# Output projection and feed-forward joined into one stage, with the sums moved into the layer before

## Chip, cores and metric

The kernel runs on one core of a Trainium2 chip. The metric is device time in microseconds of one execution, the median of several runs. TensorE is called PE, VectorE DVE, ScalarE ACT, GpSimd POOL, and SyncE SP; SP issues most DMA transfers.

## What is computed

A transformer-like block on a graph of 1250 nodes with 1024 features. Everything is normalised, then a two-layer graph network (GraphSAGE) and a linear attention are added to the input, then a quantised feed-forward part with a depthwise convolution is added to that. Cut to what matters here:

```python
xn = layernorm(x)
h = relu(xn @ W_self0 + mean_of_neighbours(xn) @ W_neigh0 + b0)
graph = h @ W_self1 + mean_of_neighbours(h) @ W_neigh1 + b1      # second layer
att = linear_attention(xn) @ w_out + b_out                       # output projection
x1 = x + graph + att
n = layernorm(x1)
q = clip(round(n * s), -128, 127) / s        # s = 127 / max|n| of the row
h = silu(conv3(q @ ternary(w1).T, conv_w) + conv_b)   # 512 wide, along the nodes
out = x1 + quantised(h) @ ternary(w2).T
```

Products in fp32 accuracy are made of three matmuls on split operands (hi x hi, lo x hi, hi x lo); the splits are a cast on ACT (hi) and a subtraction on DVE (lo). The feed-forward products use bf16 codes and are one matmul each.

## The kernel before

The nodes are ten tiles of 125 rows (`NT`, `M`). The program is a sequence of stages, each with its own semaphores and a barrier behind it: `stage_nodes`, `stage_sage0`, `stage_attention`, `stage_sage1` (the second graph layer), `stage_mix` (output projection, sum, normalisation, codes) and `stage_ffn` (feed-forward). Within a stage every engine has its own program, whose order is written out by hand; engines meet by semaphores alone. An engine that waits holds up all that stands behind it in its program.

`stage_sage1` goes over four panels of 256 output columns. For each panel PE first makes the ten neighbour products (`ps_p`, line 132 to 134), then, tile by tile, the product with the self weights (`ps_s`) and the aggregation with the adjacency (`ps_a`, lines 1669 and 1671). ACT scales the aggregate into `mean` (L1608), DVE adds `ps_s` into `mid` (L1636), SP stores it to DRAM (L1583). The neighbour weights of the first panel (`next_raw`) are there before the stage begins; ACT casts them (L1595), DVE makes their low half (L1620), and PE's first product waits for that. SP issues the self weights (L1568) and then the adjacency in five pairs of tiles.

`stage_mix` begins with the load of the four panels of `w_out` (L1729) and of the operands `o_hi`, `o_lo` (L1732, L1733), then the two biases (L1746), then `mid` and `x` of the first tiles. ACT and DVE split the weights panel by panel (L1784, L1809). POOL adds the biases once (L1771) and then, per tile, x and the bias to `mid` (L1776, L1778). PE makes two half products of 512 columns a tile, 24 matmuls each; DVE adds them to `mid` (L1826), takes statistics, normalises, finds the largest absolute value, scales, rounds and clips (L1829 to L1853); PE turns the codes (L1871) and ACT keeps them in `qT` (L1792). x1 goes to DRAM and is read again in the next stage.

`stage_ffn` makes the first dense product for all nodes (L1970), four chunks of 128 hidden units, each scaled by DVE (L2082), convolved by ACT and DVE (L2029, L2089, L2091) and put through SiLU (L2017). Then, tile by tile: PE turns the result (L1980), DVE finds the scale (L2104 to L2109), ACT scales (L2037), DVE rounds and clips (L2115, L2116), PE turns the codes (L1987), ACT keeps them (L2049), PE makes the second dense product (L1996), DVE and ACT take its halves (L2122, L2043), POOL adds x1 to the second half (L2062), and SP stores the tile.

## Time and profile before

| | us |
|---|---|
| median of 3 runs | 1602.73 (1600.1 to 1603.12) |
| profiled execution | 1598.6 |
| its span, first to last instruction | 1596.7 |
| PE busy | 1444.0 (90%) |
| DVE busy | 797.5 (50%) |
| ACT busy | 549.3 (34%) |
| POOL busy | 260.2 (16%) |
| mean granted clock of PE, share of full speed | 0.966 |

The profile is of one execution of the program. The span is the time from its first to its last instruction; busy shares are means over stages that have different limits. Times inside the profile count from the start of the span: the second graph layer runs from 1031 to 1360, the output projection from 1363 to 1518, the feed-forward from 1519 to the end.

### The profile page before, as it was taken

To read this page: it belongs to the slowest core of one execution; us is meant where nothing else is said; L and a number is where in the kernel's file an instruction comes from. 1 tells how busy PE (TensorE), PEld (TensorE's weight loads), DVE (VectorE), ACT (ScalarE), POOL (GpSimd) and SP (SyncE) were. 2 spreads that over 40 slices of the span, in tenths; PEclk is the share of its full clock that TensorE was granted. 3 is DMA by queue.
4 is the path that set the end of the run, shared out by engine and by line. 5 is a ranking of instruction groups with operands and counts; after the bars stand their busy time and mean duration, and the time that the engine had idled before them with its cause. 6 is when DMAs were issued, how large, how long until landed. Compare 5 with 4: busy or idle time off the path is not lost. (4 is left out here: it accounts for less than half of the span.)

```text
span 1596.7 us, 25363 instructions
## 1 busy us (share of the span) xinstructions
PE 1444.0 (90%) x9720; PEld 1347.9 (84%) x9720; DVE 797.5 (50%) x1517; ACT 549.3 (34%) x1241; POOL 260.2 (16%) x301
## 2 busy tenths in 40 slices
PE   5899899999998899999999999499999999589766
PEld 4688899999997798988988988399999999467543
DVE  7667333031412477777777777520202010289866
ACT  2358512121311364564664655420202010200143
POOL 0011000000000234334334323200000000144203
PEclk9999999999999899999999999799999999799979
DMA  8231443231413502202202203690101000888454
GB/s 224 35 90 33 147 124 102 69 104 60 136 42 104 138 8 75 62 27 76 62 27 76 63 14 124 232 200 27 59 26 59 26 7 26 259 229 209 132 129 130
DMA packets 142255, 150.51 MB, mean 94 GB/s; under 512 B 42645, under 2 KB 125605, under 8 KB 141779
## 3 DMA queue, kind: packets, MB, share of 16 engines
q1 hardware_dynamic: 140400, 144.11, 31.8%
q0 software_dynamic: 1760, 5.12, 1.2%
q8 instruction: 61, 1.00, 0.3%
q14 instruction: 34, 0.28, 0.1%
HBM read 99.89 MB, written 49.31 MB: 93 GB/s over the span
## 5 line engine op out<-in xcount | busy, mean ns | idle before, releaser
L1209 ACT ACTIVATE att_feat<-att_ps_z,att_neg_max 125x256 f32<-125x256 f32 x320 | 130.6, 479 | 186.7 <-DVE att_neg_max L1313 171.9
L1313 DVE TENSOR_REDUCE att_neg_max<-att_ps_z 125x2 f32<-125x512 f32 x160 | 103.3, 679 | 12.3 <-PE att_ps_z L1429 10.8
L132 PE MATMUL sage_ps_p<-sage_wn_hi,turned_hi 128*125 128x256 f32 x320 | 90.6, 283 | 17.6 <-DVE sage_wn_lo L1620 17.6
L1636 DVE TENSOR_TENSOR sage_mid<-sage_ps_s,sage_mean 125x256 f32<-125x256 f32 x40 | 17.0, 425 | 176.4 <-ACT sage_mean L1608 174.9
L1669 PE MATMUL sage_ps_a<-sage_p_hi,sage_adj 125*125 125x256 f32 x400 | 96.4, 281 | 0.0
L1671 PE MATMUL sage_ps_a<-sage_p_lo,sage_adj 125*125 125x256 f32 x400 | 96.3, 281 | 0.0
L132 PE MATMUL sage_ps_p<-graph_wide_hi,turned_hi 128*125 128x256 f32 x320 | 90.8, 284 | 4.7 <-PEq L92 2.8
L1318 DVE TENSOR_TENSOR att_k_lo<-att_feat,att_k_hi 125x512 fp32r<-125x512 f32 x80 | 64.9, 825 | 57.0 <-POOL att_k_hi L1164 57.0
L133 PE MATMUL sage_ps_p<-graph_wide_lo,turned_hi 128*125 128x256 f32 x320 | 90.4, 282 | 0.0
L133 PE MATMUL sage_ps_p<-sage_wn_lo,turned_hi 128*125 128x256 f32 x320 | 90.4, 282 | 0.0
L134 PE MATMUL sage_ps_p<-graph_wide_hi,turned_lo 128*125 128x256 f32 x320 | 90.2, 282 | 0.0
L134 PE MATMUL sage_ps_p<-sage_wn_hi,turned_lo 128*125 128x256 f32 x320 | 90.2, 282 | 0.0
L132 PE MATMUL sage_ps_s<-sage_ws_hi,turned_hi 128*125 128x256 f32 x320 | 90.0, 281 | 0.0
L134 PE MATMUL sage_ps_s<-sage_ws_hi,turned_lo 128*125 128x256 f32 x320 | 89.9, 281 | 0.0
L133 PE MATMUL sage_ps_s<-sage_ws_lo,turned_hi 128*125 128x256 f32 x320 | 89.8, 281 | 0.0
L132 PE MATMUL mix_ps_x<-mix_w_hi,mix_o_hi 128*125 128x512 f32 x160 | 66.3, 414 | 24.7 <-DVE mix_w_lo L1809 19.3
L1414 PE MATMUL att_ps_g<-turned_hi,att_wk_hi 128*128 128x418 f32 (+1 forms) x192 | 72.3, 376 | 15.8 <-DVE att_wk_lo L1302 15.8
L990 PE MATMUL sage_ps_n<-graph_adj,sage_p_lo 125*128 125x418 f32 (+1 forms) x240 | 84.5, 352 | 0.0
L988 PE MATMUL sage_ps_n<-graph_adj,sage_p_hi 125*128 125x418 f32 (+1 forms) x240 | 84.4, 352 | 0.0
L1608 ACT ACTIVATE sage_mean<-sage_ps_a,all_inv_col 125x256 f32<-125x256 f32 x40 | 18.9, 473 | 179.8 <-PE sage_ps_a L1671 179.8
L132 PEld LDWEIGHTS sage_ps_p<-sage_wn_hi,turned_hi 128*125 128x125 f32 x320 | 60.1, 188 | 17.8 <-issue 17.8
L1671 PEld LDWEIGHTS sage_ps_a<-sage_p_lo,sage_adj 125*125 125x125 f32 x400 | 74.3, 186 | 0.0
(273 smaller groups left out, 4444.5 us busy)
## 6 DMA issues: line engine op xcount, KB each, us to landing
sage_raw_f<-in_L_ffn_w SPq DMA_DIRECT2D x16, 512.0 KB, 4.0
adj_dram<-graph_adj SPq DMA_DIRECT2D x1, 5468.8 KB
sage_adj<-adj_dram SPq DMA_DIRECT2D x5, 1093.8 KB
att_raw_v<-v SPq DMA_DIRECT2D x8, 625.0 KB
oT_hi<-att_att_hi SPq DMA_DIRECT2D x40, 125.0 KB, 1.8
oT_lo<-att_att_lo SPq DMA_DIRECT2D x40, 125.0 KB, 1.9
turned_hi<-hT_hi SPq DMA_DIRECT2D x8, 625.0 KB
turned_lo<-hT_lo SPq DMA_DIRECT2D x8, 625.0 KB
```

The source lines that it names most:

```text
L132: pe.matmul(out, lh, rh, start=first, stop=False)
L133: pe.matmul(out, lh, rl, start=False, stop=False)
L134: last = pe.matmul(out, ll, rh, start=False, stop=final)
L988: pe.matmul(ps_n[t][:, 0:WIDTH[t]], p_hi[0:M, a, at], adj[0:M, a, cols(t)], start=(a == 0), stop=False)
L990: last = pe.matmul(ps_n[t][:, 0:WIDTH[t]], p_lo[0:M, a, at], adj[0:M, a, cols(t)], start=False, stop=(a == NT - 1))
L1209: last = nc.scalar.activation(feat[0:M, t % 2, h * NF:(h + 1) * NF], ps_z[t % 2][0:M, h * NF:(h + 1) * NF], ACT.Exp, bias=neg_max[0:M, t % ...
L1313: nc.vector.tensor_reduce(neg_max[0:M, t % 2, :], ps_z[t % 2][0:M, :].rearrange("p (h f) -> p h f", h=2), AX_X, ALU.max, negate=True).then ...
L1318: nc.vector.tensor_tensor(k_lo[0:M, t % 2, :], feat[0:M, t % 2, :], k_hi[0:M, t % 2, :].bitcast(F32), ALU.subtract).then_inc(k_ready, 1)
L1414: pe.matmul(out, w_hi[n][:, k, :], xT_hi[:, k, cols(t)], start=(k == 0), stop=False)
L1608: nc.scalar.activation(mean[0:M, t % 2, :], ps_a[t % 2][0:M, 0:PW], ACT.Copy, scale=inv_col[0:M, t:t + 1]).then_inc(mean_ready, 1)
L1669: pe.matmul(ps_a[t % 2][0:M, 0:PW], adj[0:M, a, tile(t)], p_hi[0:M, a, :], start=(a == 0), stop=False)
L1671: last = pe.matmul(ps_a[t % 2][0:M, 0:PW], adj[0:M, a, tile(t)], p_lo[0:M, a, :], start=False, stop=(a == NT - 1))
```

## The change

`stage_mix` and `stage_ffn` become one stage, `stage_tail`. PE's program goes through the tiles and places the feed-forward of tiles t-3 and t-2 between the half products of tile t; DVE's and ACT's programs are interleaved in the same way. x1 stays in SBUF (`mid` is loaded into it, and the product is added in place), the scaling to codes moves from DVE to ACT (`quant`), and the result is stored from x1 by POOL's queue. The loops over pairs are written out.

`stage_sage1` takes over the sums: SP loads both biases and, tile by tile, a piece of x; POOL adds the biases once; DVE adds x and bias, adds that to `mean`, and then makes `mid` as before. DVE's program begins with a wait for the biases' sum. In the last panel SP loads three panels of `w_out` and the first projection operand into memory that the stage no longer needs, and ACT and DVE split two of these panels behind tiles 1 and 6. The adjacency is laid out pair by pair. The fourth panel and the feed-forward weights are loaded by POOL at the start of `stage_tail`.

The core of the diff:

```diff
 stage_sage1, SyncE:
             load_w("s", 0)
+            for v, to in ((b_graph, bias), (b_out, bias2)):
+                sp.dma_start(to[:, :], v.rearrange("(a n) -> a n", a=1).to_broadcast([P, D])).then_inc(bias_in, 16)
+            for t in range(2):
+                load_base(t, 0)
             for i in range(PAIRS):
...
+                else:
+                    sp.wait_ge(w_ready["n"], NPAN)
+                    sp.dma_start(out_raw[0][:, :, :], panel(w_out, 0, PW)).then_inc(out_in[0], 16)
                 for t in range(NT):
+                    if last and t == 4:
...
                     sp.dma_start(mid_dram[tile(t), ds(j * PW, PW)], mid[0:M, t % 2, :]).then_inc(mid_out[t % 2], 16)
+                    if t + 2 < NT:
+                        load_base(t + 2, j)
 stage_sage1, GpSimd:
+            pool.wait_ge(bias_in, 32)
+            nc.gpsimd.tensor_tensor(bias[:, :], bias[:, :], bias2[:, :], ALU.add).then_inc(bias_ready, 1)
 stage_sage1, VectorE:
                 for t in range(NT):
+                    dve.wait_ge(base_in[t % 2], j * (16 * NT // 2) + 16 * (t // 2 + 1))
+                    nc.vector.tensor_tensor(x_in[0:M, t % 2, :], x_in[0:M, t % 2, :], bias[0:M, ds(j * PW, PW)],
+                                            ALU.add).then_inc(base_ready, 1)
+                    dve.wait_ge(base_ready, j * NT + (t + 1))
+                    dve.wait_ge(mean_ready, j * NT + (t + 1))
+                    nc.vector.tensor_tensor(mean[0:M, t % 2, :], mean[0:M, t % 2, :], x_in[0:M, t % 2, :],
+                                            ALU.add).then_inc(sum_ready, 1)
...
+            dve.wait_ge(bias_ready, 1)
             dve.sem_inc(p_ready, 2)
             dve.sem_inc(mid_ready, 2)
             for i in range(2):
                 dve.sem_inc(mid_out[i], 16)
             split_w("n", 0)
 stage_tail, TensorE (in place of the two stages' programs):
+            product(0, 0)
+            product(1, 0)
+            product(0, 1)
+            product(1, 1)
+            product(2, 0)
+            turn(0)
+            product(2, 1)
+            turn(1)
+            for t in range(3, NT):
+                product(t, 0)
+                if t % 2:
+                    g = (t - 3) // 2
+                    spread_steps(g)
+                    turn(t - 1)
+                    first_dense(g)
+                    if g >= 1:
+                        turn_code(2 * g - 2, t - 1)
+                    if g >= 2:
+                        second_dense(2 * g - 3)
+                else:
+                    g = (t - 4) // 2
+                    turn(t - 1)
+                    turn_s(2 * g)
+                product(t, 1)
+                if t % 2:
+                    if g >= 1:
+                        turn_s(2 * g - 1)
+                        second_dense(2 * g - 2)
+                elif g >= 1:
+                    turn_code(2 * g - 1, t - 1)
+            turn(LAST_T)
+            spread_steps(PAIRS - 1)
+            turn_s(6)
+            first_dense(PAIRS - 1)
+            turn_code(5, LAST_T)
+            second_dense(5)
+            for u in (7, 8, 9):
+                turn_s(u)
+                turn_code(u - 1, LAST_T)
+                second_dense(u - 1)
+            turn_code(LAST_T, LAST_T)
+            second_dense(LAST_T)
 stage_tail, ScalarE:
+            def quant(t):
+                act.wait_ge(var_ready, t + 1)
+                nc.scalar.activation(norm_x[0:M, t, 3:4], norm_x[0:M, t, 2:3], ACT.Sqrt).then_inc(root_ready, 1)
+                act.wait_ge(scaled, t + 1)
+                nc.scalar.activation(y[0:M, :], y[0:M, :], ACT.Copy, bias=ROUND,
+                                     scale=norm_x[0:M, t, 7:8]).then_inc(q_ready, 1)
...
+            quant(0)
+            keep(0)
+            quant(1)
...
+                    row(g)
+                    keep(t - 1)
+                    convolve(g)
+                    fetch(ACT.Sqrt)
+                    if g >= 1:
+                        keep_code(2 * g - 2)
+                    if g >= 2:
+                        second_half(2 * g - 3)
+                    quant(t)
+                    if g >= 1:
+                        second_half(2 * g - 2)
+                else:
+                    g = (t - 4) // 2
+                    if g >= 1:
+                        steps(2 * g - 1)
+                    keep(t - 1)
+                    steps(2 * g)
+                    quant(t)
+                    fetch(ACT.Silu)
+                    if g >= 1:
+                        keep_code(2 * g - 1)
 stage_tail, VectorE:
+                if t % 2:
+                    add(t, 0)
+                    hidden(g)
+                    if g >= 2:
+                        result(2 * g - 3)
+                    add(t, 1)
+                    norm(t)
+                    if t == LAST_T:
+                        scale(5)
+                    codes_of(t)
+                    if g >= 1:
+                        result(2 * g - 2)
+                else:
+                    if g >= 1:
+                        scale(2 * g - 1)
+                    add(t, 0)
+                    if g >= 1:
+                        codes2(2 * g - 1)
+                    scale(2 * g)
+                    codes2(2 * g)
+                    add(t, 1)
+                    norm(t)
+                    codes_of(t)
 stage_tail, SyncE and GpSimd:
+            load_o(1)
+            for t in range(3):
+                load_mid(t)
+            for t in range(2, NT):
+                sp.wait_ge(x_done, place[t - 2, 1] + 1)
+                load_o(t)
...
+            pool.dma_start(raw3[:, :, :], panel(w_out, 3, PW)).then_inc(raw_in, 16)
+            pool.dma_start(w1T[:, :, :], w1T_dram).then_inc(f_in, 16)
+            pool.dma_start(w2T[:, :, :], w2T_dram).then_inc(f_in, 16)
...
+                nc.gpsimd.tensor_tensor(x1[0:M, u, BANK:D], res[0:M, u % 2, :], x1[0:M, u, BANK:D],
+                                        ALU.add).then_inc(added, 1)
+                pool.wait_ge(added, u + 1)
+                pool.wait_ge(res_ready, u + 1)
+                spread_dma(pool, out[tile(u), :], x1[:, u, :], res_out)
```

`product(t, i)` is the half product i of tile t, `turn` the transposition of its codes, `first_dense(g)` the first dense product of the pair g of tiles, `turn_s`, `turn_code` and `second_dense` the second half of the feed-forward for one tile. On DVE `add` is the sum with its statistics, `norm` the normalisation up to the row's scale, `codes_of` rounding and clipping, `hidden(g)` the scaling and convolution of a pair; on ACT `keep` copies turned codes to `qT`, `convolve(g)` is its part of the convolution with SiLU, `steps`, `keep_code` and `second_half` its part of the last product.

## Rows read from the trace of the kernel before

**Rows 1.** Busy time by stretch: PE, PEld, DVE, ACT, POOL, then granted clock, DMA share, GB/s.

```profile
1440.00:1512.00 72.00, 65.68 (x324) 51.74 (x322) 65.67 (x123) 8.18 (x13) 24.65 (x11) 0.98 0.68 180
1570.00:1580.00 10.00, 7.42 (x43) 4.33 (x42) 9.07 (x20) 4.29 (x8) 3.81 (x3) 1.00 0.37 119
```

**Rows 2.** In order of time, ACT: the kept codes of two tiles (start, duration, idle before).

```profile
1493.54 1.00 ACT L1792 COPY codes_qT<-mix_ps_t 128x1000 bf16 x1 [8.25 <-PE mix_ps_t L1871]
1505.20 0.99 ACT L1792 COPY codes_qT<-mix_ps_t 128x1000 bf16 x1 [7.02 <-PE mix_ps_t L1871]
```

**Rows 3.** In order of time, the start of the output projection: SP, ACT, POOL, PE.

```profile
1363.46 1.05 SPq L1729 DMA_DIRECT2D mix_raw<-in_L_mix_w_out  x2
...
1368.79 1.90 ACT L1784 CAST mix_w_hi<-mix_raw 128x2048 fp32r<-128x2048 f32 x1 [9.44 <-DMA mix_raw<-in_L_mix_w_out]
1371.81 1.90 ACT L1784 CAST mix_w_hi<-mix_raw 128x2048 fp32r<-128x2048 f32 x1 [1.12 <-DMA mix_raw<-in_L_mix_w_out]
...
1388.04 2.37 POOL L1771 TENSOR_TENSOR mix_bias<-mix_bias 128x1024 f32<-128x1024 f32 x1 [360.24 <-DMA mix_bias<-in_L_mix_b_out]
...
1376.13 0.76 PE L132 MATMUL mix_ps_x<-mix_w_hi,mix_o_hi 128*125 128x512 f32 x1 [17.29 <-DVE mix_w_lo L1809]
...
1385.66 0.49 PE L132 MATMUL mix_ps_x<-mix_w_hi,mix_o_hi 128*125 128x512 f32 x1 [2.02 <-DVE mix_w_lo L1809]
```

**Rows 4.** In order of time, the start of the second layer: SP, ACT, DVE, PE.

```profile
1031.28 0.39 SPq L1568 DMA_DIRECT2D sage_raw_s<-in_L_gnn_W_self  x1
...
1031.22 1.90 ACT L1595 CAST sage_wn_hi<-later_next_raw 128x2048 fp32r<-128x2048 f32 x1 [11.62 <-SPq L1570]
...
1033.15 2.29 DVE L1620 TENSOR_TENSOR sage_wn_lo<-later_next_raw,sage_wn_hi 128x2048 fp32r<-128x2048 f32 x1 [11.80 <-ACT sage_wn_hi L1595]
...
1035.58 0.57 PE L132 MATMUL sage_ps_p<-sage_wn_hi,turned_hi 128*125 128x256 f32 x1 [17.61 <-DVE sage_wn_lo L1620]
```

**Rows 5.** Waits, 1025 to 1362: who waited for whom, us in total, times, longest.

```profile
DVE sage_mid L1636 <- ACT sage_mean L1608: 174.9, 38, 4.9
```

**Rows 6.** In order of time, DVE in the last tile of the projection.

```profile
1507.69 0.68 DVE L1826 TENSOR_TENSOR mix_x<-mix_ps_x,mix_mid 125x512 f32<-125x512 f32 x1
...
1512.99 0.15 DVE L1846 TENSOR_SCALAR mix_big<-mix_big 125x1 f32<-125x1 f32 x1
...
1515.24 0.69 DVE L1853 TENSOR_SCALAR mix_code<-mix_y 125x1024 bf16<-125x1024 f32 x1
```

**Rows 7.** Groups by line, 1520 to 1597: count, busy us, mean ns of one, idle before.

```profile
L2037 ACT ACTIVATE ffn_y<-ffn_ps_s,ffn_big 125x512 f32<-125x512 f32 x10 | 6.9, 689 | 0.9 <-DVE ffn_big L2108 0.9
L2091 DVE SCALAR_TENSOR_TENSOR ffn_mixed<-ffn_h,ffn_cw,ffn_mixed 128x625 f32<-128x625 f32 x8 | 7.0, 870 | 0.3
...
L2104 DVE TENSOR_REDUCE ffn_big<-ffn_ps_s 125x1 f32<-125x512 f32 x10 | 6.8, 684 | 0.4 <-PE ffn_ps_s L1980 0.4
```

**Rows 8.** DMA issues, 1355 to 1597: count, KB each, median us to landing.

```profile
mix_o_lo<-oT_lo SPq DMA_DIRECT2D x10, 500.0 KB, 6.8
```

**Rows 9.** In order of time, POOL: its last add.

```profile
1591.21 1.26 POOL L2062 TENSOR_TENSOR ffn_res<-ffn_res,ffn_x 125x512 f32<-125x512 f32 x1 [0.92 <-ACT ffn_res L2043]
```

**Rows 10.** Busy time of PE alone by stretch, granted clock, DMA share, GB/s.

```profile
29.00:30.00 1.00, 1.00 (x4) 0.50 1.16 107
...
355.00:357.00 2.00, 0.56 (x5) 1.00 1.04 376
357.00:360.00 3.00, 3.00 (x28) 1.00 0.44 158
...
1383.60:1385.70 2.10, 0.07 (x2) 1.00 1.09 397
1386.70:1390.00 3.30, 3.30 (x9) 0.50 1.04 246
```

**Rows 11.** In order of time, PE: two second dense products (start, duration).

```profile
1553.94 3.56 PE L1996 MATMUL ffn_ps_o<-codes_w2T,ffn_codeT 128*125 128x512 bf16 x8
...
1558.39 1.94 PE L1996 MATMUL ffn_ps_h<-codes_w2T,ffn_codeT 128*125 128x512 bf16 x8 [0.17 <-ACT ffn_codeT L2049]
```

More of the change, by code:

```diff
@@ L1934, in stage_ffn @@
         added = m.sem("added")
-        res_out = [m.sem(f"res_out{b}") for b in range(2)]
+        res_out = m.sem("res_out")
+        blank = m.sem("blank")
         chain = m.sem("chain")
         block = stack.enter_context(nc.Block())
-        HALVES = (slice(0, N // 2), slice(N // 2, N))
-        shifted = lambda piece, by: slice(piece.start + by, piece.stop + by)
+        UNITS = [(0, 0), (1, 0), (0, 1), (1, 1)] + [(t, i) for t in range(2, NT) for i in range(2)]
+        place = {unit: n for n, unit in enumerate(UNITS)}
@@ new lines, in turn, with spread_steps @@
+            def turn(t):
+                pe.wait_ge(code_ready, t + 1)
+                if t:
+                    pe.wait_ge(kept, t)
+                if t >= 5:
+                    pe.wait_ge(c_kept, t - 4)
+                for k in range(KC):
+                    last = pe.transpose(ps_t[:, k * P:k * P + M], code[0:M, t % 2, k * P:(k + 1) * P], ident_b[0:M, 0:M])
+                last.then_inc(turned, 1)
+            def spread_steps(g):
+                pe.wait_ge(code_ready, 2 * g + 2)
+                if g:
+                    pe.wait_ge(h_ready, HC * g)
+                for t in GROUPS_T[g][0], GROUPS_T[g][0] + 1:
+                    last = pe.matmul(ps_h[1][:, PW + t % 2 * M:PW + (t % 2 + 1) * M],
+                                     step_x[0:M, t:t + 1].to_broadcast([M, P]), ident[0:M, 0:M], start=True, stop=True)
+                last.then_inc(spread, 1)
@@ L1969, in _, with first_dense @@
+            def first_dense(g):
+                if g == 0:
+                    pe.wait_ge(f_in, 32)
+                pe.wait_ge(kept, 2 * g + 2)
+                for c in range(HC):
+                    if c == 1:
+                        pe.wait_ge(row_ready, g + 1)
+                    if HC * g + c >= 2:
+                        pe.wait_ge(h_ready, HC * g + c - 1)
                     for k in range(KC):
-                        last = pe.matmul(ps_h[t][:, 0:WIDTH[t]], w1T[:, k, c * P:(c + 1) * P], qT[:, k, cols(t)],
+                        last = pe.matmul(ps_h[c % 2][:, 0:PAIR], w1T[:, k, c * P:(c + 1) * P], qT[:, k, g % 2, :],
@@ new lines, in convolve, with steps @@
+            def convolve(g):
+                middle(g, 0)
+                middle(g, 1)
+                for c in range(HC):
+                    silu(g, c)
+                    if c + 2 < HC:
+                        middle(g, c + 2)
+            def steps(u):
+                act.wait_ge(scale_ready, u + 1)
+                if u >= 2:
+                    act.wait_ge(code2_ready, u - 1)
+                nc.scalar.activation(y2[0:M, u % 2, :], ps_s[0:M, :], ACT.Copy, bias=ROUND,
+                                     scale=unit[0:M, u, 2:3]).then_inc(y2_ready, 1)
@@ L2065, in _ @@
+            fetch(ACT.Silu)
+            steps(5)
+            keep(LAST_T)
+            row(PAIRS - 1)
+            steps(6)
+            convolve(PAIRS - 1)
+            for u in (7, 8, 9):
+                keep_code(u - 2)
+                steps(u)
+                second_half(u - 2)
+            for u in (8, 9):
+                keep_code(u)
+                second_half(u)
         @block.vector
@@ new lines, in _ @@
+            add(2, 0)
+            add(2, 1)
+            norm(2)
+            codes_of(2)
+            dve.wait_ge(c_in, 32)
+            for t in range(3, NT):
+                g = (t - 3) // 2
+                if t % 2:
+                    add(t, 0)
+                    hidden(g)
+                    if g >= 2:
+                        result(2 * g - 3)
[17 more added lines that the diff above has]
+                    codes_of(t)
@@ L2142, in program @@
+            codes2(5)
+            scale(6)
+            hidden(PAIRS - 1)
+            codes2(6)
+            for u in (7, 8, 9):
+                scale(u)
+                result(u - 2)
+                codes2(u)
+            result(8)
+            result(9)
 def program(nc, x, edges, W_self0, W_neigh0, b0, W_self1, W_neigh1, b1, w_qkv, w_out, b_out, proj,
```

668 lines of the change are left out of this document (295 added, 373 removed).

## Prediction

> **What bounds the kernel now.** I read the busy time by stretch first, then the waits, then the rows in order of time at the three places that the change touches. In the output projection the stretch from 1440 to 1512 has PE and DVE both busy over nine tenths, PE at a granted clock of 0.98 [rows 1]; a tile comes every 11.66 us [rows 2]. In the second half of the feed-forward PE is busy only 7.4 of 10 us [rows 1], because each tile goes DVE, ACT, DVE, PE, ACT and back. Ahead of the projection PE stands still 17.29 us for the split of the output weights, and ahead of the second layer 17.6 us for the split of its own weights [rows 3, 4]. So the tail, from the first transfer of the projection at 1363.5 to the end of the span at 1596.7, is 233.2 us, of which some 13 are a load that could have been made earlier.
>
> **Ahead of the second layer.** The change adds one wait: DVE's program in `stage_sage1` now begins with a wait for `bias_ready`. Behind it are queued the first weight split and the two increments without which PE may not start. `bias_ready` is POOL's add of the two biases, and that needs two broadcast loads which SP issues behind the 1 MB of self weights. Today ACT and SP begin at 1031.2 to 1031.3, DVE splits at 1033.15 and PE starts at 1035.58 [rows 4]. A first load of 1 MB took 5.33 us from issue to ACT (1363.46 to 1368.79), the next megabyte 3.0 more [rows 3]. The two biases are together one more megabyte, so they land at 1031.28 + 5.33 + 3.02 = 1039.6; POOL's add of the same shape took 2.37 [rows 3], which makes 1042.0, and DVE starts at 1042.05 in place of 1033.15: **8.9 us later**, nothing beside it, since PE waits for this split alone. If the biases land with the first megabyte it is 5.9, if the adjacency behind them takes its share of the queues some 11. I take 8.9, from the nearest rows.
>
> **Inside the second layer.** Per tile DVE gets two more adds of 125x256, and SP one more load of 125 KB. PE's group of one tile takes over 5 us and DVE stands waiting for ACT 4.6 us of it (174.9 over 38 tiles) [rows 5], so 40 x 2 adds cost nothing while they stay under that; only the last tile's extra add shows, about 0.4 us (the existing add of that size). The two weight splits placed behind tiles 1 and 6 of the last panel are 1.90 on ACT and 2.29 on DVE [rows 4], 4.2 in a group of over 5: hidden. The three weight panels and the first projection operand are issued 10 us or more ahead of their use.
>
> **The new tail, to the third code.** I walk the written orders of PE, DVE and ACT with measured durations. The origin is the release of the stage. One half product (24 matmuls) takes 7.5 us after a long stop (1376.13 to 1385.66 less 2.02 [rows 3]) and 5.6 at full clock ((11.66 less some 0.5 of transposes)/2 [rows 2]). From the second add of a tile to its code is a chain on DVE: 5.30 to the first small step after the reduction [rows 6], less one small step (0.19), two small steps (0.4), the scaling now on ACT (estimate 1.13, from ACT's 0.69 for 512 [rows 7] and twice the elements), and two passes of 0.7 [rows 6]: **8.1 us**, in which DVE does nothing else, as `codes_of` waits in place. PE begins at 0 where it now begins 12.7 later. The fourth weight panel is still fetched, on POOL's queue, against the second tile's operand: both about 9 us, then splits of 1.9 and 2.3 one after the other, so the first tile's second half starts at 14.7 and ends at 20.3. Code 1: 28.5. Tile 2's operand may be loaded only from 20.3 on and lands 6.8 us after its issue [rows 8], so `turn(0)` ends at 33.4. ACT's order has `keep(0)` ahead of `quant(1)`, so DVE's normalisation of tile 1 waits some 3.9 us: code 2 at 40.5, code 3 at **50.0** (bounds 47, if the loads land early, to 54).
>
> **A full pair of tiles (t odd, then even), from code t.** PE: turn 0.5, first dense of a pair 32 x 0.115 = 3.7 (250 columns), second codes 0.25, second dense 1.75, then the second half product 5.6: 11.9. Only there can DVE add: code t+1 at 20.0, or 20.5 as POOL's add then runs beside the last pass. Meanwhile PE has done a transposition, a second dense and the next first half (to 20.1). `turn_s` of the next tile needs ACT's steps, which need DVE's `result` and `scale` (0.75 + 1.1) and 0.69 on ACT [rows 7]: 23.1; 0.5 for it, 5.6 for the half product, 8.1: 37.4, and 0.4 because `turn(6)` waits for `keep_code`: **37.8**. PE's own work is 33.4, so two engines take turns, not one that is full. The first pair has no second dense and no result: 32.9. The second lacks one second dense: 35.7. Tile 9 alone: 21.2. Sum **127.6**.
>
> **The drain.** After code 10 the last hidden pair runs with nothing to cover it, at steps of DVE such as 870 ns for 625 elements [rows 7]: second dense of tile 5 can start at 9.8. From there each tile is a round: scale 1.1, steps 0.7, second half 0.6, kept code 0.6, second dense 1.75, `turn_s` 0.65, that is 5.4. Four rounds and the last add and store (4.2 from the last POOL add's end, 1591.21 + 1.26, to the end of the span [rows 9], some 0.5 more because POOL issues the store): **40.0**. At full clock the tail is 50.0 + 127.6 + 40.0 = 217.6, which is 15.6 less than today.
>
> **The clock.** That sum holds only if PE stays at 2.4 GHz. After a stop of 2.02 us at 1383.6 the granted clock was 0.50 for 3.3 us, shortly after work had begun again [rows 10]. Six stops of 1.9 to 3.2 us lie between other work of PE in this trace, the first shortly before the 0.50 at 29 and the last this one, and each was followed by such a stretch; a stop of under 1.5 us in 355 to 357 was not [rows 10]. Half speed for 3.4 us is 1.7 us lost. The walk leaves PE waiting 2.0 to 2.7 us seven times (before `turn(2)`, `turn(3)`, `turn(4)`, `turn(6)`, `turn(8)`, and before `turn_s(2)` and `turn_s(4)`), each time at the head of the chain to the next code. I take five of the seven, as some will come out under 1.9: 8.5 us; bounds 0 and 11.9. In the drain PE waits 3 us in each round, and there a second dense took 3.56 in place of 1.94 [rows 11]: four times 1.75, **7.0**; bounds 0 and 8.
> The Trainium skill, page "TensorE: Matmul & The Clock Gate", section "A second HAM failure mode: psum-queue depth-cycling", has it that small pauses between groups of matmuls, taken often enough, let the clock swing between its two levels, which speaks against this change. By that rule all seven waits count and the last case below is the one; the row at 355 to 357 does not bear it out for short pauses.
>
> **The sum.** Tail 217.6 + 8.5 + 7.0 = 233.1 against 233.2: the joined stage gives back what it gains. The bias wait adds 8.9 and the last tile 0.4: +9.2. The profiled execution took 1598.6 (span 1596.7 and 1.9 around it) and is 4.1 under the median of the runs, 1602.7; it becomes 1607.8, and the median **1612**.
>
> **Rivals.**
> (a) The clock holds: waits under 1.9 us, as the walk may be off by half a microsecond on each. Then all 15.5 go: 1612 - 15.5 = 1596.5, faster. For it: PE's work is 33.4 of 37.8, and the stretch 1570 to 1580, 74% busy in short waits, ran at 1.00 [rows 1]. Against: the waits are worked out at 2.0 and above. Chance 0.30.
> (b) In between: biases land with the first megabyte (-3.0), four of the eleven slow stretches don't happen (-6.9): 1602, no change. Chance 0.15.
> (c) Every wait costs, and the fourth weight panel lands 4 us late on POOL's queue: +3.4 + 4 = 1619. Chance 0.10.
> (d) It doesn't do what it says: the prefetched panels land late in the second layer, and PE stands at the start of the tail as it does now: 12.6 more, 1624.6. Against it: 10 us or more of lead for a transfer that took 5.3. Chance 0.03.
> The forecast, 1612 with 1606 to 1618 of its own, has 0.42.
>
> **How the numbers follow.** Slower by over 0.2% (3.2 us, about what a measurement here can tell): forecast, (c), (d): 0.55. Within: 0.15. Faster: 0.30. The range runs from under (a), 1593, to between (c) and (d), 1622; outside lie the lower half of (a) and (d).
>
> **What would show it.** In the profile of the changed kernel: PE's first matmul of the second layer at about 1044.5, waiting for DVE's split, that for POOL's bias add (if it starts at 1036, the wait is worth nothing). PE's first matmul of the tail some 5 us after its last of the second layer instead of 17.3. Codes about 19 us apart in the middle at full clock, 20 to 21 with slow stretches. Granted clock in the middle of the tail near 0.9, and near 0.7 in the drain; if it reads 0.98 throughout, (a) is right. The forecast is wrong altogether if DVE's chain from second add to code is far from 8.1, or if PE waits for operands in the middle of the tail.

## The result, and the profile after

| | before | changed kernel |
|---|---|---|
| median, us | 1602.14 (1600.1 to 1603.12, 4 runs) | 1619.29 (1618.52 to 1624.77, 4 runs) |
| ratio, 95% interval | | 1.0116 [1.0091, 1.0141] |
| span of the profiled execution | 1596.7 | 1616.6 (its execution: 1618.52) |
| PE busy | 1444.0 (90%) | 1457.3 (90%) |
| granted clock of PE | 0.966 | 0.961 |

The change makes the kernel 17 us slower. The forecast was 1612, some 9 us slower: the sign is right, and the forecast growth is about half of the measured one. 1619 lies above the forecast's own case (1606 to 1618), at the figure of its rival (c).

First the start of the second layer, in order of time: ACT, SP, DVE, PE (start, duration, engine, line, operation, idle before and its releaser). The stage begins with ACT at 1032.05; it answers to [rows 4].

```profile
1032.05 1.90 ACT L1639 CAST late_wn_hi<-later_next_raw 128x2048 fp32r<-128x2048 f32 x1 [9.57 <-SPq L1585]
...
1032.53 0.57 SPq L1588 DMA_DIRECT2D sage_bias<-in_L_gnn_b  x1
1033.15 1.38 SPq L1588 DMA_DIRECT2D sage_bias<-in_L_mix_b_out  x1
...
1043.48 2.29 DVE L1672 TENSOR_TENSOR late_wn_lo<-later_next_raw,late_wn_hi 128x2048 fp32r<-128x2048 f32 x1 [19.25 <-POOL sage_bias L1633]
...
1045.91 0.57 PE L132 MATMUL sage_ps_p<-late_wn_hi,turned_hi 128*125 128x256 f32 x1 [24.96 <-DVE late_wn_lo L1672]
```

Before, DVE's split followed ACT's cast by 1.93 us; now it follows by 11.43, and its releaser is POOL's sum of the biases. PE starts 13.86 us into the stage, where it was 4.36 [rows 4].

Then the start of the joined stage, PE, ACT and DVE. It answers to [rows 3].

```profile
1374.16 0.76 PE L132 MATMUL tail_ps_x<-late_out_hi,late_o 128*125 128x512 f32 x1 [5.25 <-PEq L92]
...
1387.98 0.79 PE L132 MATMUL tail_ps_x<-late_out_hi,late_o 128*125 128x512 f32 x1 [5.40 <-DMA late_o<-oT_lo]
...
1386.47 1.90 ACT L1990 CAST late_out_hi<-tail_raw 128x2048 fp32r<-128x2048 f32 x1 [9.06 <-DMA tail_raw<-in_L_mix_w_out]
...
1388.41 2.29 DVE L2118 TENSOR_TENSOR late_out_lo<-tail_raw,late_out_hi 128x2048 fp32r<-128x2048 f32 x1 [8.67 <-ACT late_out_hi L1990]
...
1396.50 0.69 DVE L2126 TENSOR_TENSOR tail_x<-tail_ps_x,tail_x 125x512 f32<-125x512 f32 x1 [1.34 <-PE tail_ps_x L134]
...
1402.03 0.69 DVE L2126 TENSOR_TENSOR tail_x<-tail_ps_x,tail_x 125x512 f32<-125x512 f32 x1 [4.11 <-PE tail_ps_x L134]
...
1409.46 0.69 DVE L2151 TENSOR_SCALAR tail_code<-tail_y 125x1024 bf16<-125x1024 f32 x1
...
1415.39 0.17 DVE L2136 RECIPROCAL tail_norm_x<-tail_norm_x 125x1 f32<-125x1 f32 x1 [3.35 <-ACT tail_norm_x L1998]
...
1430.32 0.69 DVE L2151 TENSOR_SCALAR tail_code<-tail_y 125x1024 bf16<-125x1024 f32 x1
```

PE no longer stands 17.3 us for the split; its stop at the stage's start is 5.25. But PE gets the second tile's operand only 13.8 us after the first matmul, its half product lasts until DVE's sum at 1396.50, the fourth weight panel is split only at 1390.7, and the third code is ready at 1431.0, 56.9 us after the first matmul. Behind PE's stop for the operand the clock is at half (PE alone: us, busy, granted clock, DMA share, GB/s):

```profile
1387.98:1393.50 5.52, 5.52 (x13) 0.50 1.02 290
```

The whole of the joined stage, PE's waits (waiter, releaser, us in total, times, longest):

```profile
PE tail_ps_t L1890 <- DVE tail_code L2151: 18.9, 7, 7.1
PE tail_ps_o L1940 <- ACT tail_codeT L2051: 13.0, 5, 3.9
PE tail_ps_x L132 <- DMA late_o<-oT_lo: 5.8, 2, 5.4
PE tail_ps_x L132 <- PEq L92: 5.2, 1, 5.2
PE tail_ps_t L1890 <- ACT tail_codeT L2051: 4.8, 2, 2.4
PE tail_ps_s L1921 <- ACT tail_y L2044: 3.9, 2, 2.0
```

And what the clock does. First busy time by stretch (PE, PEld, DVE, ACT, POOL, granted clock, DMA share, GB/s): the middle, which answers to the first line of [rows 1], and the drain; then PE alone, two of the stops with the stretches behind them, which answer to [rows 10].

```profile
1440.00:1512.00 72.00, 61.33 (x320) 48.40 (x319) 46.67 (x108) 26.29 (x42) 2.38 (x3) 0.93 0.34 93
...
1569.00:1616.00 47.00, 26.33 (x120) 17.80 (x120) 17.92 (x45) 13.79 (x25) 13.30 (x17) 0.75 0.21 66
```

```profile
1466.00:1468.00 2.00, 0.99 (x14) 1.00 0.00 0
1468.00:1472.00 4.00, 4.00 (x37) 1.00 0.03 6
1487.00:1489.00 2.00, 0.35 (x3) 1.00 0.24 70
1489.00:1493.00 4.00, 4.00 (x13) 0.57 0.31 97
```

Between the third and the tenth code six stretches like the last one, each of some 3.4 us near 0.50, begin at 1431, 1451.5, 1489, 1506, 1530 and 1547. The stop before 1467 (2.19 us) is the one of seven that none followed. In the drain, the second dense products (start, duration, idle before):

```profile
1580.76 3.22 PE L1940 MATMUL tail_ps_o<-tail_w2T,tail_codeT 128*125 128x512 bf16 x8 [3.86 <-ACT tail_codeT L2051]
...
1587.75 3.38 PE L1940 MATMUL tail_ps_o<-tail_w2T,tail_codeT 128*125 128x512 bf16 x8 [2.71 <-ACT tail_codeT L2051]
...
1594.75 3.55 PE L1940 MATMUL tail_ps_o<-tail_w2T,tail_codeT 128*125 128x512 bf16 x8 [2.71 <-ACT tail_codeT L2051]
...
1606.59 1.94 PE L1940 MATMUL tail_ps_o<-tail_w2T,tail_codeT 128*125 128x512 bf16 x8 [1.02 <-ACT tail_codeT L2051]
```

A round is 7.0 us, and the product takes 3.2 to 3.6 in it, against 1.94 for the last one, which runs at full clock. Ahead of the first round PE stands 7.08 us for the tenth code, and behind it the clock reads 0.50 to 1574.4 (PE alone):

```profile
1569.20:1574.40 5.20, 5.20 (x29) 0.50 0.32 98
```

### The profile page after: what moved, and what is told of

Read it like the earlier page. It is cut to its first block and busy times, and to the rows that moved or that the text cites. A ratio compares the mean times of both kernels' runs of the same rounds, so it can differ in the third digit from the quotient of the medians.

```text
span 1616.6 us, 25296 instructions
## 1 busy us (share of the span) xinstructions
PE 1457.3 (90%) x9784; PEld 1363.5 (84%) x9784; DVE 802.5 (50%) x1589; ACT 579.6 (36%) x1295; POOL 225.0 (14%) x306
## 5 line engine op out<-in xcount | busy, mean ns | idle before, releaser
L132 PE MATMUL sage_ps_p<-late_wn_hi,turned_hi 128*125 128x256 f32 x320 | 90.6, 283 | 25.0 <-DVE late_wn_lo L1672 25.0
L1734 PE MATMUL sage_ps_a<-sage_p_hi,late_adj 125*125 125x256 f32 x400 | 96.4, 281 | 0.0
L1736 PE MATMUL sage_ps_a<-sage_p_lo,late_adj 125*125 125x256 f32 x400 | 96.3, 281 | 0.0
L133 PE MATMUL sage_ps_p<-late_wn_lo,turned_hi 128*125 128x256 f32 x320 | 90.5, 283 | 0.0
L134 PE MATMUL sage_ps_p<-late_wn_hi,turned_lo 128*125 128x256 f32 x320 | 90.2, 282 | 0.0
L132 PE MATMUL sage_ps_s<-late_ws_hi,turned_hi 128*125 128x256 f32 x320 | 89.9, 281 | 0.0
L133 PE MATMUL sage_ps_s<-late_ws_lo,turned_hi 128*125 128x256 f32 x320 | 89.8, 281 | 0.0
L134 PE MATMUL sage_ps_s<-late_ws_hi,turned_lo 128*125 128x256 f32 x320 | 89.7, 280 | 0.0
L132 PE MATMUL tail_ps_x<-late_out_hi,late_o 128*125 128x512 f32 x160 | 69.1, 432 | 11.2 <-DMA late_o<-oT_lo 5.8
L1736 PEld LDWEIGHTS sage_ps_a<-sage_p_lo,late_adj 125*125 125x125 f32 x400 | 74.3, 186 | 0.0
```

Source lines behind the costliest of these rows:

```text
L132: pe.matmul(out, lh, rh, start=first, stop=False)
L133: pe.matmul(out, lh, rl, start=False, stop=False)
L134: last = pe.matmul(out, ll, rh, start=False, stop=final)
L1734: pe.matmul(ps_a[t % 2][0:M, 0:PW], adj[0:M, t // 2, a, of(t)], p_hi[0:M, a, :], start=(a == 0), stop=False)
L1736: last = pe.matmul(ps_a[t % 2][0:M, 0:PW], adj[0:M, t // 2, a, of(t)], p_lo[0:M, a, :], start=False, stop=(a == NT - 1))
```

## Experiments

All kernels are the changed one with the edit shown. Ratios are against the kernel before, run beside them: 15 runs (1601.66) for the bias wait moved alone, the weights held back and either set of small matmuls, which the table calls fillers; 11 runs (1601.75) for the two kernels with the operand loaded early; 24 runs (1600.78) for the other four. Since the start of the second layer moved by up to 3 us from one execution to the next (ACT's cast at 1032.05 to 1035.13), the parts of a profile are counted from marks of its own. Each row below is one profile, worked out from its timeline:

| kernel | stage start to PE's first matmul | stage start to tail | tail to third code | third to tenth code | tenth code to end |
|---|---|---|---|---|---|
| forecast at full clock | 13.3 | | 50.0 | 127.6 | 40.0 |
| forecast with clock | | | 50.0 | 136.1 | 47.0 |
| changed kernel | 13.9 | 342.1 | 56.9 | 138.1 | 47.5 |
| bias wait moved | 4.4 | 346.7 | 52.8 | 138.3 | 47.3 |
| late weights held back | 14.3 | 343.8 | 54.2 | 136.0 | 47.0 |
| fillers in the middle | 15.1 | 344.6 | 54.0 | 128.5 | 47.9 |
| fillers in the drain | 14.0 | 342.3 | 54.9 | 136.6 | 38.5 |
| kept codes later | 14.7 | 344.2 | 50.1 | 136.4 | 47.4 |
| bias wait and split moved | 4.4 | 333.9 | 52.8 | 136.6 | 48.1 |
| tail edits together | 15.3 | 344.5 | 55.9 | 128.6 | 38.5 |
| all edits together | 4.4 | 333.7 | 51.3 | 128.8 | 38.6 |
| second operand early | 14.0 | 343.7 | 53.3 | 136.3 | 47.2 |
| all, and operand early | 4.4 | 333.8 | 51.9 | 128.7 | 38.5 |

"Tail" is PE's first matmul of the joined stage, a code is ready at the end of DVE's last pass (L2151 in the changed kernel).

### The bias wait moved to where the sum is used

```diff
 stage_sage1, VectorE:
-            dve.wait_ge(bias_ready, 1)
             dve.sem_inc(p_ready, 2)
...
                 for t in range(NT):
+                    if t == 0:
+                        dve.wait_ge(bias_ready, 1)
                     dve.wait_ge(base_in[t % 2], j * (16 * NT // 2) + 16 * (t // 2 + 1))
```

> The changed kernel with DVE's wait for the sum of the biases moved from the head of its program in the second layer to the first use of the sum (tile 0 of each panel). Theory (the wait at the head is the loss there): DVE's first split starts as soon as ACT's half is there, PE's first product of the layer about 9.5 us earlier, the time 1619.3 - 9.5 = about 1610. Rival (what stands behind the biases in the queue, self weights and adjacency, would be waited for instead): PE starts earlier but stands later in the first panel, under 3 us gained, 1616 to 1619.

Measured: 1619.77 us (4 runs), ratio 1.0106 [1.0089, 1.0123]: no gain over the changed kernel. In order of time, ACT and PE in this kernel:

```profile
1084.84 1.90 ACT L1639 CAST late_wn_hi<-later_next_raw 128x2048 fp32r<-128x2048 f32 x1 [14.43 <-DMA later_next_raw<-in_L_gnn_W_neigh]
...
1038.69 0.57 PE L132 MATMUL sage_ps_p<-late_wn_hi,turned_hi 128*125 128x256 f32 x1 [17.88 <-DVE late_wn_lo L1672]
...
1090.38 0.58 PE L132 MATMUL sage_ps_s<-late_ws_hi,turned_hi 128*125 128x256 f32 x1 [9.94 <-DVE sage_mid L1697]
```

The wait at the head is gone, PE starts 4.4 us after the stage's start. But PE comes to the first aggregations earlier, and there ACT and DVE have the split of the next panel's neighbour weights in their programs ahead of the first `mean` and `mid`. Those weights lie behind the adjacency, and now behind biases and x as well: ACT waits 14.43 us for them, and PE stands 9.94. In the kernel before, ACT waited for the same weights too, and PE lost nothing:

```profile
1070.45 1.91 ACT L1595 CAST sage_wn_hi<-later_next_raw 128x2048 fp32r<-128x2048 f32 x1 [4.57 <-DMA later_next_raw<-in_L_gnn_W_neigh]
```

PE's clock by stretch in the edited kernel shows the rest of the bill (us, busy, granted clock, DMA share, GB/s); the last line is the start in the changed kernel:

```profile
1038.70:1044.70 6.00, 6.00 (x28) 0.50 0.97 288
...
1085.70:1090.30 4.60, 0.00 (x0) 0.50 0.06 20
1090.40:1095.90 5.50, 5.50 (x26) 0.50 0.28 84
...
1045.90:1048.70 2.80, 2.79 (x13) 0.50 1.11 202
```

Half clock lasts 6.0 us at the start (2.9 in the changed kernel: 1.6 us more lost) and 5.5 us behind the stop (2.8 lost). 9.5 - 1.6 - 9.94 - 2.8 = -4.8; the stage's start to the tail is 4.6 longer. So the wait was real, and removing it alone uncovers a second one behind the same queue of transfers. The 1.6 us at the start need not be the edit's: over all profiles, the kernel before included, this stretch at half clock lasts 2.9 to 6.0 us, whether PE starts early or late.

### The same, and the next weights split later

```diff
 stage_sage1, ScalarE and VectorE:
-                if not last:
-                    split_w("n", j + 1)
                 for t in range(NT):
...
+                    if not last and t == 5:
+                        split_w("n", j + 1)
```

> The first experiment again (VectorE waits for the sum of the biases only at the first tile of a panel's second half) with one more edit: the split of the next panel's neighbour weights is moved from ahead of the tiles to behind tile 5 on ScalarE and on VectorE. Theory (the wait for the biases hides a queue of transfers: in the first experiment TensorE started 9.5 us earlier after the stage's start and then stood still 9.94 us, because both engines waited for those weights, which lie behind adjacency, biases and x): the stop goes, and with it the stretch at half clock behind it; 1619.3 - 9.9 - 1.7 = about 1608. Rival (the transfers themselves are late, whatever is queued where): the pieces of x for tile 2 and on lie behind 2 MB of weights, VectorE waits for those instead, and 5 to 10 us of the stop stay: 1613 to 1619.

Measured: 1607.21 us (10 runs), ratio 1.0036 [1.0019, 1.0053]. PE's waits from the start of the second layer on:

```profile
PE sage_ps_p L132 <- DVE late_wn_lo L1672: 18.2, 1, 18.2
PE tail_ps_t L1891 <- DVE tail_code L2152: 17.4, 7, 7.1
```

The 9.94 has gone and nothing came in its place; ACT now casts those weights at 1101.78 without a wait. DVE does wait for pieces of x, as the rival had it (8.5 us in three waits, the longest 6.34), but PE has no wait for it. From the stage's start to the tail it is 333.9, 8.2 under the changed kernel (about the 9.5 less 1.5 of clock at the start). The medians differ by 12.1; of the rest, 4.1 us stand in the third code (52.8 against 56.9), which differs from profile to profile. This shows that the loss at the head was the bias wait, and that moving it alone does not get rid of it. The split moved alone was not run.

### The feed-forward weights held back

```diff
 stage_tail, GpSimd:
             pool.dma_start(raw3[:, :, :], panel(w_out, 3, PW)).then_inc(raw_in, 16)
+            pool.wait_ge(x_done, 2)
             pool.dma_start(w1T[:, :, :], w1T_dram).then_inc(f_in, 16)
```

> The changed kernel with the loads of the two feed-forward weights (2 MB, POOL's queue) held back until the first two half products of the tail are done. Theory (the start of the tail is bound by transfers that share the engines): the second half product starts 3 to 5 us earlier than the 13.8 us after the first, the third code about as much earlier, the time 1614 to 1616. Rival (the 500 byte pieces of the projection's operand set its time, whatever else moves): less than 1 us, 1619.

Measured: 1618.01 us (4 runs), ratio 1.0091 [1.0065, 1.0117]. The second half product starts 9.99 us after the first in place of 13.8. But in the kernel with fillers in the middle, which loads these weights as early as the changed kernel does, it starts after 10.1. So the 13.8 is not the rule, and this experiment does not show that the 2 MB of weights cost anything.

### The second tile's operand loaded early

```diff
 stage_sage1, SyncE:
-                        for i, dram in enumerate((oT_hi_dram, oT_lo_dram)):
+                        for u, i, k in ((0, 0, KC), (0, 1, KC), (1, 0, KC), (1, 1, 6)):
...
 stage_tail, SyncE:
-            load_o(1)
+            sp.sem_inc(o_in[1], 16)
+            sp.dma_start(o[:, 1, 1, 6:KC, :].bitcast(F32),
+                         oT_lo_dram[:, tile(1)].rearrange("(c p) n -> p c n", p=P)[:, 6:KC, :]).then_inc(o_in[1], 16)
```

> The changed kernel with the second tile's projection operand loaded, but for a quarter of its low half, in the last part of the second layer, beside the first tile's. The term that was mis-sized is the time from the joined stage's first matmul to the third code: 52.8 to 56.9 us in the profiles with the written order of codes, 50.0 forecast; TensorE stood still 2.5 to 5.7 us for this operand and then ran its half product at half clock. Theory (the operand is what is late): the second half product starts some 6 us after the first in place of 10.0 to 13.8, there is no stop and no half clock there, the first code comes at 30 to 31, the third at 51 to 52, and the whole is 2 to 4 us under the changed kernel: about 1616. Rival (the fourth weight panel sets the start of the first tile's second half at 16.6 in any case, or the extra load delays the last stores of the second layer): nothing, or 1 to 2 us worse: 1619 to 1621.

Measured: 1619.42 us (5 runs), ratio 1.0106 [1.009, 1.0123]: the rival. In order of time, PE and DVE:

```profile
1376.12 0.76 PE L132 MATMUL tail_ps_x<-late_out_hi,late_o 128*125 128x512 f32 x1 [5.50 <-PEq L92]
...
1393.10 0.56 PE L132 MATMUL tail_ps_x<-late_out_hi,late_o 128*125 128x512 f32 x1 [3.94 <-DVE tail_x L2129]
...
1389.78 2.29 DVE L2121 TENSOR_TENSOR late_out_lo<-tail_raw,late_out_hi 128x2048 fp32r<-128x2048 f32 x1 [8.09 <-ACT late_out_hi L1993]
...
1400.58 0.69 DVE L2129 TENSOR_TENSOR tail_x<-tail_ps_x,tail_x 125x512 f32<-125x512 f32 x1 [5.44 <-PE tail_ps_x L134]
```

The stop for the operand is gone, and PE stands 3.94 us for DVE's first sum instead, which stands in DVE's program behind the split of the fourth panel. The first tile's second half starts 17.0 us after the first matmul, and the first code comes at 32.6. The other profiles without the later kept codes, the changed kernel's aside, have the first code at 31.9 to 32.7. So the operand is one of two things that are late; the fourth weight panel, through that split, is the other and comes nearly as late.

### The first tile's codes kept later

```diff
 stage_tail, ScalarE:
             quant(0)
-            keep(0)
             quant(1)
+            keep(0)
```

> One edit: in ScalarE's program of the joined stage the kept codes of the first tile come behind the quantisation of the second tile, not ahead of it. In the profile of the changed kernel VectorE waits 3.35 us for the second tile's root, which stands behind the kept codes in ScalarE's order. Theory (the order costs what it shows): that wait goes, the third code comes some 3 us earlier after the stage's first matmul (56.9 us in the changed kernel, 54 to 55 in other profiles of it), and the whole about 1616. Rival (the kept codes are wanted at once): the second transposition cannot begin before the first tile's codes are kept, TensorE comes later by as much, and the time stays at 1618 to 1620.

Measured: 1614.28 us (5 runs), ratio 1.0076 [1.005, 1.0103]. DVE's line that waited 3.35 us for the second tile's root now reads:

```profile
1412.84 0.17 DVE L2136 RECIPROCAL tail_norm_x<-tail_norm_x 125x1 f32<-125x1 f32 x1 [0.27 <-ACT tail_norm_x L1998]
```

The second code follows the first by 8.2 us, DVE's bare chain, in place of 11.2; the third is at 50.1. The profile shows 3.1 us from the order; the medians differ by 5, and their intervals overlap.

### Small matmuls in PE's stops in the middle

```diff
 stage_tail, TensorE:
+            def warm(n, t):
+                m = place[t, 1] if t < NT else 2 * NT
+                pe.wait_ge(x_added, m - 1)
+                for _ in range(n):
+                    pe.matmul(ps_x[m % 2][:, 0:P], ident_b[:, :], ident_b[:, :], start=True, stop=True)
...
                     spread_steps(g)
+                    warm(24, t)
                     turn(t - 1)
...
+                    warm(24, t)
                     turn(t - 1)
+                    if g >= 1:
+                        warm(20, t)
                     turn_s(2 * g)
```

> The changed kernel with small matmuls added (identity times identity, 128 columns, into a bank that PE holds and overwrites) ahead of each transposition of codes from tile 2 on and ahead of turn_s in the even tiles, 24 and 20 of them, that is 1.3 and 1.1 us at full clock where PE stands 1.5 to 2.7 us. They add work and no result. Theory (the stretches at half clock in the middle are on the path): granted clock 1.0 through the middle, six stretches of 1.7 us gone, from third to tenth code 138 becomes about 129, the time about 1610. Rival (DVE and ACT set the pace, the slow stretches are hidden): clock 1.0 but the codes come at the same distance, 1619, or later by what the small matmuls delay, up to 1624.

Measured: 1607.97 us (8 runs), ratio 1.0042 [1.0026, 1.0057]. PE around 1483 and, by stretch, from the third to the tenth code:

```profile
1481.40 1.51 PE L1948 MATMUL tail_ps_x<-all_ident_b 128*128 128x128 bf16 x24
1483.02 0.61 PE L1890 MATMUL tail_ps_t<-all_ident_b,tail_code 125*128 125x125 bf16 x8
1483.47 1.28 PE L1948 MATMUL tail_ps_x<-all_ident_b 128*128 128x128 bf16 x20
1485.60 0.67 PE L1921 MATMUL tail_ps_s<-all_ident,tail_h 128*125 128x128 f32 x4 [0.84 <-ACT tail_y L2054]
```

```profile
1431.00:1559.00 128.00, 115.23 (x776) 93.70 (x776) 89.59 (x206) 53.98 (x89) 10.73 (x13) 0.98 0.26 73
```

The small matmuls write to a bank that is free there and add nothing to the result. Twenty-four of them, 1.5 us, fill most of a wait. The granted clock of the stretch is 0.98 (0.91 in the changed kernel from its third code to its tenth). Third to tenth code fell from 138.1 to 128.5, 9.6 us; six stretches of 3.4 us at half speed are 10.2. PE still waits for the same chains: 0.8 to 1.3 us are left of each wait behind the small matmuls.

### Small matmuls in PE's stops of the drain

```diff
 stage_tail, TensorE:
+            warm(100, NT)
             turn(LAST_T)
...
+            warm(50, NT)
             second_dense(5)
             for u in (7, 8, 9):
                 turn_s(u)
                 turn_code(u - 1, LAST_T)
+                warm(30, NT)
                 second_dense(u - 1)
```

> The changed kernel with such small matmuls in the drain alone: 100 ahead of the last transposition (PE stands 7.1 us there), 50 ahead of the second dense product of tile 5 (3.9 us) and 30 ahead of those of tiles 6 to 8 (2.7 us each). Theory (half clock in the drain is on its path): second dense products back to 1.9 us, the rounds 5.3 in place of 7.0, the first dense product of the last pair faster as well, 47.5 from the tenth code to the end becomes 38 to 40, the time about 1611. Rival (the round is ACT and DVE): rounds stay at 7.0, 1619 or a little later.

Measured: 1608.56 us (8 runs), ratio 1.0037 [1.0021, 1.0054]. The second dense products in the drain:

```profile
1577.51 1.94 PE L1940 MATMUL tail_ps_o<-tail_w2T,tail_codeT 128*125 128x512 bf16 x8 [1.06 <-ACT tail_codeT L2060]
...
1582.82 1.94 PE L1940 MATMUL tail_ps_o<-tail_w2T,tail_codeT 128*125 128x512 bf16 x8 [1.03 <-ACT tail_codeT L2060]
...
1588.12 1.94 PE L1940 MATMUL tail_ps_o<-tail_w2T,tail_codeT 128*125 128x512 bf16 x8 [1.03 <-ACT tail_codeT L2060]
```

The round is 5.3 us in place of 7.0, each product 1.94 in place of 3.2 to 3.6; the drain is 38.5 in place of 47.5.

### The edits together

The next kernel has both sets of small matmuls and the later kept codes, with the second layer of the changed kernel.

> The two experiments with small matmuls in TensorE's stops (in the middle of the joined stage and in its drain) and the new place of the first tile's kept codes, together; the second layer as in the changed kernel. The small matmuls write to a bank that is free there and are not part of the result. Theory (the granted clock takes 8.5 us in the middle and 7 in the drain, as separate terms): the gains add up, 11 and 11 and some 3 us: about 1594, faster than the kernel before. Rival (the gains overlap, as other engines set the pace once the clock holds): not under 1602.

Measured: 1599.17 us (12 runs), ratio 0.9981 [0.9967, 0.9995], 20 under the changed kernel where 25 were expected. Middle (128.6) and drain (38.5) are as in the single experiments, so those gains add. The third code is at 55.9 in this profile: PE waits 5.67 us for the second tile's operand and 2.17 for the third's. That would cover the shortfall, but one profile does not show it for the median.

With the two edits in the second layer as well:

> The last kernel together with the two edits in the second layer (VectorE's wait for the sum of the biases at the first tile of a panel's second half, and the split of the next neighbour weights behind tile 5). Theory: the joined stage is worth 15.6 us at full clock, as forecast, and the head of the second layer need not cost anything: about 1583 to 1585, 17 under the kernel before. Rival (the pieces of x come late, so the head keeps its 9 us): 1592 to 1595.

Measured: 1588.38 us (6 runs), ratio 0.9915 [0.9894, 0.9936]: faster than the kernel before by 12.4 us, 3 to 5 short of the expected 1583 to 1585. The kernel before was not run with small matmuls in its own stops, and it too has stretches at half clock (0.50 from 1544 to 1557, in its feed-forward), so the 12.4 is not the worth of the joining alone. Middle and drain by stretch:

```profile
1420.00:1548.00 128.00, 120.74 (x874) 99.00 (x871) 89.28 (x205) 53.77 (x88) 10.81 (x13) 1.00 0.27 73
1548.00:1587.00 39.00, 25.08 (x260) 20.31 (x260) 18.22 (x45) 13.97 (x25) 13.29 (x17) 0.96 0.26 80
```

And with the second tile's operand loaded early on top:

> The combination of both stages' edits that took 1588.4 us, with the second tile's operand loaded early as well. Theory: third code at 47 to 48 us in place of 51.3, the rest as it is: about 1585. Rival: the early load delays the last stores of the second layer by as much: 1588.

Measured: 1588.84 us (6 runs), ratio 0.9919 [0.9902, 0.9937], the rival again. The first code comes 1.6 us earlier (32.0), but then PE waits 2.45 us for the third tile's operand, and the third code is at 51.9.

## Why the prediction was right or wrong

In the profiled executions the span grew by 19.9 us where +9.2 was forecast; the medians differ by 17.2, since the profiled execution of before was 3.5 under its median and that of the changed kernel 0.8. Term by term, with PE's first matmul of the tail in the place of the stage's release:

| term | forecast | changed kernel | difference |
|---|---|---|---|
| start of the tail, against before | +9.3 | 1374.16 - 1363.46 = +10.7 | +1.4 |
| to the third code | 50.0 | 56.9 | +6.9 |
| third to tenth code, with clock | 136.1 | 138.1 | +2.0 |
| drain, with clock | 47.0 | 47.5 | +0.5 |
| sum (of the terms before rounding) | | | +10.7 |

**Ahead of the second layer: right.** The wait is 9.5 us against 8.9, with the chain as written out: broadcasts, POOL's add (at 1040.72, forecast 1039.6), DVE's split, PE. That is 0.6 of the +1.4 in the table; the other 0.8 is that the whole layer began later in this execution (1032.05 against 1031.22). The forecast took it for a plain wait. That it also hid the late arrival of the next weights was not seen in it: their transfer is one of those that stand behind a wait that is moved, and ACT's 4.57 us for it in the trace of before, without a loss on PE, was the row to read. For the forecast itself this cost nothing, as nothing was removed there.

**Inside the second layer: right.** No stop of PE in the last panel for the two added splits, no stop for the added sums; rival (d) falls with PE's 5.25 at the start of the tail.

**To the third code: the term that was too small.** It is the first code: 36.0 us after the first matmul against 28.5. The two later distances were 11.2 and 9.6 against 12.0 and 9.5. The forecast gave both loads about 9 us and let the first tile's second half start at 14.7. Its two splits do not make that (9, 1.9 and 2.3 are 13.2); the second tile's operand and its half product at full clock do (9 and 5.6), and that was the path. In the changed kernel's profile the operand let PE go on at 13.8, 4.7 us later. The half product behind that stop then took 8.4 in place of 5.6, as the clock read 0.50 from 1388.0 to 1393.5. With the 5.6 of the first tile's second half and DVE's chain as forecast, these 4.7 and 2.8 are the whole 7.5. The fourth panel was late too (cast at 12.3, split by 16.5), but PE came to it only at 22.0, so it cost nothing there; it comes into force when the operand is early, and then the first code stood at 32.6. In the profiles without the operand loaded early it let PE go on after 10.0 to 13.8, and the first code came at 31.9 to 36.0: some 3.4 us of the 7.5 are in every profile, the rest belongs to the changed kernel's own. Across the profiles without the later kept codes the whole term was 52.8 to 56.9, so the forecast's bound of 54 was too low. The wait for `keep(0)` was put at 3.9; it was 3.35, and taking it away brought 3.1.

**DVE's chain: right.** 8.1 forecast; from the second sum (1402.03) to the end of the first code (1410.15) it is 8.12.

**A full pair of tiles: right.** At full clock 127.6 was forecast; with the clock held by small matmuls it measured 128.5 to 128.8 in four profiles.

**The clock in the middle: right in size, but not by its rule.** Seven waits of 2.0 to 2.7 us were forecast and seven came (2.51, 2.66, 2.19, 2.42, 2.43, and two in two pieces of 1.45 and 1.96); five were taken to cost 1.7 each, six did in this profile. Five was a fair choice: of the seven profiles without small matmuls there, five have 136.0 to 136.6 from the third to the tenth code, two 138.1 and 138.3. The experiment took back 9.6, against 8.5. The forecast's line at 1.9 us, read from the trace of before, does not hold, as the same stops fare differently from one execution to the next. In the changed kernel the stop of 2.66 us was followed by 0.50 and that of 2.19 was not; with the weights held back it was the other way round (2.66 ahead of the first stretch below, 2.17 ahead of the second). With fillers in the drain even a stop of 1.58 was followed by 0.50 (the third; 1.4 us of work at 1.00 lie between). PE alone:

```profile
1452.60:1456.00 3.40, 3.36 (x23) 1.00 0.00 0
1468.00:1471.00 3.00, 3.00 (x18) 0.50 0.02 5
...
1423.40:1426.80 3.40, 3.40 (x10) 0.50 1.13 315
```

The Trainium skill, page "TensorE: Matmul & The Clock Gate", section "A second HAM failure mode: psum-queue depth-cycling", has small pauses between groups of matmuls swing the clock between its levels; the changed kernel's trace agrees for six of the seven waits, and the one of 2.19 that no slow stretch followed is outside it.

**The drain: right in sum, by two errors that cancel.** 40.0 at full clock and 7.0 for the clock (bounds 0 and 8) were forecast; with the clock held it is 38.5, and the clock costs 9.0. A round was put at 5.4 and is 5.3, and each of four rounds loses 1.7; the rows that the forecast cites give 1.62 (3.56 less 1.94), not 1.75. The other 2.2 stand ahead of the first round and were not in the forecast: behind the stop of 7.08 us the first dense product of the last pair runs at half clock, so the second dense product of tile 5 starts 11.6 us after the tenth code, and 9.4 with small matmuls. The 0.5 us for the store on POOL's queue stood on no row: from the end of POOL's last add to the end of the span it is 6.0 us in the changed kernel, where the forecast had 4.2 and 0.5.

**The rivals.** (a) asked for waits under 1.9 us; they were not. (b) asked for biases that land with the first megabyte; the wait was 9.5 us. (c), every wait and a late fourth panel, is nearest in time (1619), but in part by luck: six of seven waits cost, and the panel was 3.3 us late rather than 4 without being on the path; the second operand, which was, it did not name. It had a chance of 0.10. The 9 us of both loads stood in the forecast without a row for such a mix of transfers, so a later landing should have had a larger share.

## What to carry to other kernels

When two stages are joined so that engines take turns, price the short stops as well as the work: here most stops of 2 to 3.4 us cost some 1.7 us each in clock behind them, and with those of the drain 19 us in all, more than the 15.6 that the joined stage was to gain at full clock; small matmuls into a free bank, placed in front of the waits, took that back.
A wait at the head of a stage may be the cover of a transfer further down. Before removing it, look at what the same queue still has to deliver and which program holds its split ahead of other work.
The landing of transfers at the start of a stage needs a range, as several megabytes are issued at once there.

## What was not expected of the hardware

The same operand of 1 MB, with the same transfers beside it, let PE go on 10.1 us after the first matmul in one profile (fillers in the middle) and 13.8 in another (the changed kernel). What makes that difference was not found.
What PE had to work at half clock had no one length. At the start of the second layer it was 6.0 us with the bias wait moved and 2.9 in the kernel before, though PE came 4.4 us after the stage's start in both; behind the stop of 9.94 us it was 5.5, behind stops of 2 to 2.7 us some 3.4. Behind the long stops it is what is left of a longer stretch when PE comes back: within the stop of 9.94 us, from 1085.7 on, the clock read 0.50 already. Nor did the length of a stop tell whether such a stretch followed: one of 1.58 us was followed, one of 2.66 was not.
